# Keys and values of linear attention as three products of high and low terms, with their context in single buffers

### What does this kernel compute?

```python
def forward(queries, keys, values, Wq, bq, Wk, bk, Wv, bv, Wo, bo):   # queries = layernorm(x), keys = values = ctx
    q = (queries @ Wq + bq).reshape(N, L, H, -1)                      # N = 128, L = 128, 256 channels, H = 16 heads
    k = (keys @ Wk + bk).reshape(N, L, H, -1)
    v = (values @ Wv + bv).reshape(N, L, H, -1)
    qp, kp = elu(q) + 1.0, elu(k) + 1.0
    # per head: out[t] = qp[t] . sum over s <= t of kp[s] v[s]
    Z = cumsum(qp, axis=1)
    return (res / Z).reshape(N, L, -1) @ Wo + bo

x = x + forward(layernorm(x), ctx, ctx, ...)
x = x + experts(layernorm(x), ...)     # argmax of a small router picks one of 8 matrices of 256 x 256 for each token
```

### Which lines change?

Keys and values of groups 2 to 31 are no longer one float32 product. Weights and context are each split in a high term, which ScalarE makes by a copy into the rounded 32-bit type (`float32r`), and a low term, the difference, also in that type. A product is then high x high + high x low + low x high, accumulated in PSUM. The weights are split once, on ScalarE and VectorE; the context of a group is split in the step before its keys are made, on ScalarE and GpSimd. Rows of x, the residual and the context have one buffer each; what the first two groups need twice lies in the stage buffer, which is free then. GpSimd's residual bias and product with z, and VectorE's addition to the values, stand at other places in the step.

```diff
+F32R = mybir.dt.float32r
...
-        wk_sb = sb("wk_sb", [P, KC, D])
-        wv_sb = sb("wv_sb", [P, KC, D])
+        wk_parts = [sb(f"wk_{part}", [P, KC, D], F32R) for part in ("high", "low")]
+        wv_parts = [sb(f"wv_{part}", [P, KC, D], F32R) for part in ("high", "low")]
...
-        x_in = sb("x_in", [P, 2, GT, D])
-        x_res = sb("x_res", [P, 2, GT, D])
-        ctxT = sb("ctxT", [P, 2, KC, N])
+        x_in = sb("x_in", [P, GT, D])
+        x_res = sb("x_res", [P, GT, D])
+        ctxT = sb("ctxT", [P, KC, N])
+        ctx_parts = [sb(f"ctx_{part}", [P, KC, N], F32R) for part in ("high", "low")]
...
@@ sync
                     for upcoming in measured_in(j):
-                        sp.wait_ge(s_st1, n(upcoming, 4, -4))
+                        sp.wait_ge(s_st1, n(upcoming, 4))
                         load_rows(upcoming)
                 if norm and group_no(norm) >= AHEAD:
-                    sp.wait_ge(s_v, n(norm, 2, -2))
+                    if group_no(norm) == AHEAD:
+                        sp.wait_ge(s_v, 2)
+                    else:
+                        sp.wait_ge(s_clow, n(norm, k=-AHEAD))
                     load_context(norm)
                 if attend:
-                    if group_no(attend) >= 2:
-                        added = held(sp, n(attend, 2, -2))
-                        sp.wait_ge(s_const, POOL_MADE)
-                        sp.wait_ge(s_x1, added)
-                    sp.dma_start(x_res[:, slot(attend), :, :], of_x(attend)).then_inc(s_xr[slot(attend)], 16)
+                    if group_no(attend) >= 1:
+                        sp.wait_ge(s_x1, n(attend, 2))
+                    sp.dma_start(x_res[:, :, :], of_x(attend)).then_inc(s_xr[slot(attend)], 16)
...
@@ gpsimd
                 if attend:
-                    pool.wait_ge(s_zinv, n(attend, k=1))
-                    pool.tensor_tensor(z[:, :], z[:, :], u[:, :], ALU.mult).then_inc(s_zprod, 1)
                     scatter(slots_of(j - 1))
-                    if group_no(attend) == 0:
-                        pool.wait_ge(s_wld, WEIGHTS)
-                    pool.wait_ge(s_xr[slot(attend)], 16 * half(attend) + 16)
-                    pool.tensor_tensor(x_res[:, slot(attend), :, :], x_res[:, slot(attend), :, :],
-                                       bias_o[:, :].rearrange("p (o n) -> p o n", o=1).to_broadcast((P, GT, D)),
-                                       ALU.add).then_inc(s_xb, 1)
...
+                if attend:
+                    if group_no(attend) == 0:
+                        pool.wait_ge(s_wld, WEIGHTS)
+                    pool.wait_ge(s_xr[slot(attend)], 16 * half(attend) + 16)
+                    pool.tensor_tensor(x_res[:, :, :], x_res[:, :, :],
+                                       bias_o[:, :].rearrange("p (o n) -> p o n", o=1).to_broadcast((P, GT, D)),
+                                       ALU.add).then_inc(s_xb, 1)
+                if norm and group_no(norm) >= AHEAD:
+                    pool.wait_ge(s_chigh, n(norm, k=1 - AHEAD))
+                    pool.tensor_tensor(ctx_parts[1][:, :, :], ctxT[:, :, :], ctx_parts[0][:, :, :], ALU.subtract)\
+                        .then_inc(s_clow, 1)
+                if project:
+                    pool.wait_ge(s_zinv, n(project, k=1))
+                    pool.tensor_tensor(z[:, :], z[:, :], u[:, :], ALU.mult).then_inc(s_zprod, 1)
...
@@ scalar
+                    if group_no(norm) == AHEAD - 1:
+                        act.activation(wk_parts[0][:, :, :], wk_sb, ACT.Copy).then_inc(s_whigh, 1)
+                        act.wait_ge(s_wv, VALUE_WEIGHTS)
+                        act.activation(wv_parts[0][:, :, :], wv_sb, ACT.Copy).then_inc(s_whigh, 1)
...
                 if norm:
                     first_queries(norm, 1)
+                if norm and group_no(norm) >= AHEAD:
+                    act.wait_ge(s_ctx[slot(norm)], 16 * half(norm) + 16)
+                    act.wait_ge(s_v, n(norm, 2))
+                    act.activation(ctx_parts[0][:, :, :], ctxT[:, :, :], ACT.Copy).then_inc(s_chigh, 1)
...
@@ vector
+            def low_weights():
+                for at, (parts, w) in enumerate(((wk_parts, wk_sb), (wv_parts, wv_sb))):
+                    dve.wait_ge(s_whigh, at + 1)
+                    dve.tensor_tensor(parts[1][:, :, :], w, parts[0][:, :, :], ALU.subtract).then_inc(s_wlow, 1)
...
                 add_bias(extra_slots_of(j))
-                if in_place(project):
-                    keys(project, 0)
                 if attend:
                     dve.wait_ge(s_sb, n(attend, k=1))
                     for t in range(2):
                         masked(sc1[:, 2 + t, :, :, :, :], t, t, s_mb)
                 if in_place(project):
+                    values(project)
+                    keys(project, 0)
                     keys(project, 1)
-                    values(project)
...
@@ tensor
+            def pairs_of_parts(weights, rows):
+
+                for k in range(KC):
+                    for a, b in ((0, 0), (0, 1), (1, 0)):
+                        yield weights[a][:, k, :], rows[b][:, k, :], k == 0 and a + b == 0, k == KC - 1 and a == 1
+
+            def channels_first_parts(dst, weights, rows, h):
+                for w, r, start, stop in pairs_of_parts(weights, rows):
+                    last = pe.matmul(dst, w[:, P * h:P * h + P], r, start=start, stop=stop)
+                return last
+
+            def tokens_first_parts(dst, rows, weights, t):
+                for w, r, start, stop in pairs_of_parts(weights, rows):
+                    last = pe.matmul(dst, r[:, P * t:P * t + P], w, start=start, stop=stop)
+                return last
...
             def keys(group, h):
-                a = slot(group)
                 if h == 0:
-                    pe.wait_ge(s_ctx[a], 16 * half(group) + 16)
-                channels_first(b_a[:, h, :], wk_sb, ctxT[:, a, :, :], h).then_inc(s_k, 1)
+                    pe.wait_ge(s_wlow, 2)
+                    pe.wait_ge(s_clow, n(group, k=1 - AHEAD))
+                channels_first_parts(b_a[:, h, :], wk_parts, ctx_parts, h).then_inc(s_k, 1)
 
             def values(group):
-                a = slot(group)
                 for t in range(GT):
-                    last = tokens_first(b_b[:, t // 2, D * (t % 2):D * (t % 2) + D], ctxT[:, a, :, :], wv_sb, t)
+                    last = tokens_first_parts(b_b[:, t // 2, D * (t % 2):D * (t % 2) + D], ctx_parts, wv_parts, t)
                     if t % 2:
                         last.then_inc(s_v, 1)
```

More of the change, by code:

```diff
@@ L153, in build @@
         sc0 = stage[:, 4 * KC * 512:].rearrange("p (t g h s q) -> p t g h s q", t=GT // 2, g=RG, h=KC, s=2)
+        wk_sb = stage[:, 0:KC * D].rearrange("p (k n) -> p k n", k=KC)
+        wv_sb = stage[:, KC * D:2 * KC * D].rearrange("p (k n) -> p k n", k=KC)
+        ctxT_second = stage[:, 2 * KC * D:2 * KC * D + KC * N].rearrange("p (k n) -> p k n", k=KC)
+        x_in_second = stage[:, 2 * KC * D + KC * N:2 * KC * D + KC * N + GT * D].rearrange("p (t n) -> p t n", t=GT)
         rows2 = sb("rows2", [P, RING, ROW])
@@ L189, in build @@
         s_xs = sem("s_xs")
+        s_whigh = sem("s_whigh")
+        s_wlow = sem("s_wlow")
+        s_chigh = sem("s_chigh")
+        s_clow = sem("s_clow")
         s_q = sem("s_q")
@@ L341, in ahead, with context_of, x_in_of @@
             return norm if norm and group_no(norm) < AHEAD else None
+        def context_of(t):
+            return ctxT_second if group_no(t) == 1 else ctxT
+        def x_in_of(t):
+            return x_in_second if group_no(t) == 1 else x_in
         def of_x(t):
@@ L366, in load_rows @@
             def load_rows(load):
-                sp.dma_start(x_in[:, slot(load), :, :], of_x_tokens(load)).then_inc(s_x[slot(load)], 16)
+                sp.dma_start(x_in_of(load)[:, :, :], of_x_tokens(load)).then_inc(s_x[slot(load)], 16)
             def load_context(norm):
-                sp.dma_start(ctxT[:, slot(norm), :, :], of_ctx(norm)).then_inc(s_ctx[slot(norm)], 16)
+                sp.dma_start(context_of(norm)[:, :, :], of_ctx(norm)).then_inc(s_ctx[slot(norm)], 16)
             def load_first(first, second, third):
                 load_context(first)
-                sp.dma_start(wv_sb[:, :, :], wv.rearrange("(k p) n -> p k n", p=P)).then_inc(s_wv, 16)
+                sp.dma_start(wv_sb, wv.rearrange("(k p) n -> p k n", p=P)).then_inc(s_wv, 16)
                 sp.dma_start(x_T[:, :, :], of_xT(first)).then_inc(s_xT, 16)
@@ L582, in _ @@
         def _(act):
-            act.dma_start(wk_sb[:, :, :], wk.rearrange("(k p) n -> p k n", p=P)).then_inc(s_wk, 16)
+            act.dma_start(wk_sb, wk.rearrange("(k p) n -> p k n", p=P)).then_inc(s_wk, 16)
             for k in range(KC):
@@ L859, in step @@
                                           b_b[:, b, :].rearrange("p (t n) -> p t n", n=D),
-                                          x_res[:, slot(merge), b::2, :], ALU.add).then_inc(s_x1, 1)
```

(31 more changed lines are left out.)

### What did one profiled run look like?

The page is one execution under the profiler, slowest core; times in us unless marked ns, Lnnn a source line. Parts: engine busy times, 40 slices in busy tenths (PEclk is TensorE's granted clock), DMA queues, the critical chain, the costliest instruction groups (busy, mean ns, idle before and its releaser), DMA issues.

```text
span 1078.9 us, 37750 instructions
## 1 busy us (share of the span) xinstructions
PE 1013.4 (94%) x15784; PEld 723.3 (67%) x15784; DVE 883.4 (82%) x1924; ACT 374.8 (35%) x581; POOL 670.6 (62%) x576
## 2 busy tenths in 40 slices
PE   5789999999999999999999999999999999998873
PEld 2356666676777767767777777677777776777663
DVE  5578888789988888889888888998879888988652
ACT  1333333243433333433333334333333343432210
POOL 4343555557666666776666667766666777655665
PEclk9899999999999999999999999999999999999987
DMA  5556443445455445554554445545544455441461
GB/s 180 147 148 215 125 116 105 114 132 160 133 163 158 117 129 156 164 151 137 168 158 126 123 154 164 157 136 164 158 121 128 155 163 141 113 135 42 136 219 42
DMA packets 90920, 152.52 MB, mean 141 GB/s; under 512 B 19325, under 2 KB 57856, under 8 KB 90624
## 3 DMA queue, kind: packets, MB, share of 16 engines
q1 hardware_dynamic: 67184, 107.03, 36.5%
q0 software_dynamic: 12672, 33.84, 8.6%
q10 hardware_dynamic: 10896, 9.25, 2.7%
HBM read 98.20 MB, written 36.13 MB: 125 GB/s over the span
## 4 chain that ended last, share of the span: by engine, by line
PE 82%; DVE 7%; DMA 4%; issue 4%; POOL 2%; ACT 1%; SPq 0%; DVEq 0%; POOLq 0%
PE b_a L1030 26%; PE b_b L1035 18%; PE b_s L1132 9%; PE b_s L1057 5%; PE b_b L1080 5%; PE b_b L1090 5%; PE b_s L1070 3%; PE b_a L1025 3%; PE b_s L1098 2%; PE b_s L1117 2%; DVE stage L734 2%; PE b_b L1132 1%; DMA scales<-rstd 1%; DMA scale<-scales 1%; DVE kp L743 1%
## 5 line engine op out<-in xcount | busy, mean ns | idle before, releaser
L734 DVE TENSOR_TENSOR stage<-b_s,causal 128x1024 f32<-128x1024 f32 x192 | 225.6, 1216 | 11.6 <-PE b_s L1070 6.3
L510 POOL DMA_INDIRECT buckets<-row,place x128 | 142.0, 1109 | 34.2 <-issue 33.0
L517 POOL DMA_INDIRECT out<-rows x116 | 140.6, 1212 | 35.3 <-issue 30.9
L1030 PE MATMUL b_a<-x_T,wq_sb 128*128 128x512 f32 x256 | 129.2, 629 | 11.9 <-POOL x_T L537 6.7
L1030 PE MATMUL b_a<-ctxT,wk_sb 128*128 128x512 f32 x256 | 120.9, 616 | 10.6 <-DMA bias_k<-in_L_xattn_bk 9.2
L1035 PE MATMUL b_b<-wo_sb,attT 128*128 128x256 f32 x512 | 121.5, 392 | 6.5 <-DVE attT L948 6.5
L526 POOL TENSOR_TENSOR onehots<-onehots,onehot 128x32 bf16<-128x32 bf16 x32 | 7.9, 245 | 187.8 <-DVE place L875 187.8
L553 POOL TENSOR_TENSOR x_res<-x_res,bias_o 128x1024 f32<-128x1024 f32 x32 | 106.6, 3330 | 20.3 <-DMA x_res<-in_x 20.1
L1035 PE MATMUL b_b<-wv_sb,ctxT 128*128 128x256 f32 x512 | 118.9, 385 | 0.0
L1132 PE MATMUL b_s<-we_sb,x3T 128*128 x464 | 112.4, 385 | 2.9 <-DVE rows L841 2.2
L602 ACT ACTIVATE ex<-b_a,bias_k 128x512 f32<-128x512 f32 x64 | 44.0, 687 | 201.4 <-PE b_a L1030 187.7
(11 more groups left out here) (134 smaller groups left out, 1784.3 us busy)
## 6 DMA issues: line engine op xcount, KB each, us to landing
x_in<-in_x SPq DMA_DIRECT2D x32, 512.0 KB, 4.1
ctxT<-in_ctx SPq DMA_DIRECT2D x32, 512.0 KB
x_T<-in_xT SPq DMA_DIRECT2D x32, 512.0 KB, 4.5
qsel<-qp SPq DMA_DIRECT2D x256, 64.0 KB, 2.4
x_res<-in_x SPq DMA_DIRECT2D x32, 512.0 KB
rows<-buckets SPq DMA_DIRECT2D x116, 130.0 KB
scale<-scales ACTq DMA_DIRECT2D x32, 256.0 KB, 4.8
stage<-buckets SPq DMA_DIRECT2D x20, 130.0 KB, 3.7
```

The source lines that it names most:

```text
L510: pool.indirect_dma_start(buckets, bass.IndirectOffsetOnAxis(place[:, slot(route), t:t + 1], 0), row[:, slot(route), t, :], None).then_inc ...
L517: pool.indirect_dma_start(out.rearrange("t p n -> (t p) n"), bass.IndirectOffsetOnAxis(rows_of(i)[:, TOKEN:TOKEN + 1].bitcast(U32), 0), ro ...
L734: dve.tensor_tensor(dst.rearrange("p g h s q -> p g (h s) q"), b_s[:, :, 256 * t:256 * t + 256].rearrange("p g (a q) -> p g a q", q=C), ca ...
L1030: last = pe.matmul(dst, w[:, k, P * h:P * h + P], rows[:, k, :], start=(k == 0), stop=(k == KC - 1))
```

### What were the times without the change?

| | before |
|---|---|
| median of 3 runs | 1082.48 us (1080.18 to 1083.11) |
| the profiled execution | 1080.58 us, span 1078.9 us |
| TensorE (PE) busy | 1013.4 us, 94% of the span |
| VectorE (DVE) busy | 883.4 us, 82% |
| GpSimd (POOL) busy | 670.6 us, 62% |
| ScalarE (ACT) busy | 374.8 us, 35% |
| mean granted TensorE clock | 0.98 |
| the chain that ended last | PE 82%, DVE 7%, DMA 4%, issue 4% |

### What did the forecast say?

TensorE was taken to bound the middle of the kernel, in steps of 30.8 us; 1.65 us saved a step, about 50 us in all, gave 1033 us, between 1014 and 1056 us.

### Faster or slower?

Run time went up by 4.5%.

The changed kernel takes 1129.80 us (median of 9 runs, 1124.73 to 1135.75) against 1080.83 us: a ratio of 1.0451, 95% interval 1.0426 to 1.0476. It is slower by 49 us; 1033 us was forecast.

What follows compares the result with a forecast made beforehand.

Steps and rivals of the forecast that it cites:

- The price of the products: Keys and values on TensorE: one cycle a column in the rounded type, 2.6 to 2.9 us for keys, 2.6 to 3.0 for values.
- My strongest way to a slower kernel: Keys and values on TensorE: two cycles a column also in the rounded type, 3.6 us more in 30 steps, 1190 us; slower 0.09.
- what is added runs beside it: Subtraction on GpSimd (at most 3.33 us, busy 20.8 us a step) and copy on ScalarE (busy 11.7) run beside TensorE's work.
- The cap: VectorE's 27.8 us with its own waits leaves little under 28.5 us a step, capping the gain at some 2.2 us.
- the 42 to 65 us: TensorE's saving on keys and values: 1.4 to 2.2 us a step in 30 of the 32 groups.

### Why was the prediction wrong?

The forecast was 1033 us, from shorter keys and values on TensorE; the changed kernel took 1129.8 us, 4.5% more than before.

**The price of the products was right.** I had put an instruction in the rounded type at one cycle a column, 0.21 to 0.24 us for 512 columns and 0.107 to 0.125 us for 256. The trace has 0.24 and 0.126 us (24 in 3.03 us). Keys went from 3.63 to 2.9 us and values from 3.65 to 3.0. My strongest way to a slower kernel, two cycles a column, did not happen.

**The step that failed is "what is added runs beside it".** I weighed GpSimd's work by its busy time, 20.8 us of a step of 30.8, and took the new orders as free, so the sum had no term for them. The main cause of the loss is one of them: GpSimd's product of z with u, which moved from the beginning of the attention's step to the end of the step before. There it runs just when VectorE makes the one-hot of the router. With that product alone put back the changed kernel took 1071.3 us, 58 us less; the same move alone in the kernel before made it 1120.7 us from 1081.6.

**How it costs that much.** GpSimd's product takes 2.35 us. In these traces an operation of VectorE with two inputs in SBUF that starts in the midst of one of GpSimd's 128x1024 operations gets done only when that has ended. In 25 of the 32 steps of the changed kernel the one-hot started in the midst of the product and ended 0.05 us after it, 2.04 to 2.10 us long; in the other seven it took 0.19 us, in one of them beside a scatter of GpSimd. The early steps show it best, as three of GpSimd's operations follow one another there (timeline of the changed kernel; start us, us, engine, line, operation):

```profile
187.68 2.35 POOL L586 TENSOR_TENSOR x_res<-x_res,bias_o 128x1024 f32<-128x1024 f32 x1
189.99 2.33 POOL L591 TENSOR_TENSOR ctx_low<-ctxT,ctx_high 128x1024 fp32r<-128x1024 f32 x1
192.29 2.33 POOL L595 TENSOR_TENSOR z<-z,u 128x1024 f32<-128x1024 f32 x1
```

```profile
187.67 0.18 DVE L997 TENSOR_TENSOR logits<-b_s,bias 128x32 f32<-128x32 f32 x1
187.89 0.19 DVE L1000 TENSOR_REDUCE top<-logits 128x4 f32<-128x32 f32 x1
188.11 1.97 DVE L1002 TENSOR_TENSOR tied<-logits,top 128x32 f32<-128x32 f32 x1
190.11 2.26 DVE L1005 TENSOR_TENSOR logits<-tied,iota_m 128x32 f32<-128x32 f32 x1
192.41 0.18 DVE L1008 TENSOR_REDUCE first<-logits 128x4 f32<-128x32 f32 x1
192.63 2.04 DVE L1012 TENSOR_TENSOR onehot<-iota_m,first 128x32 bf16<-128x32 f32 x1
```

All six are small. The addition that reads PSUM (`b_s`) and the two reductions with one input take 0.18 to 0.19 us in the midst of GpSimd's work. The three with two inputs in SBUF end at 190.08, 192.37 and 194.67, each within 0.06 us of the end of one of GpSimd's three. The Trainium skill states this rule in SBUF — State Buffer, "Who interferes with whom": a DVE (VectorE) instruction with two SBUF inputs contends with a GpSimd instruction that reads SBUF, over a shared port pair that is an exclusive lock, and the order of issue decides which of the two waits. The trace agrees, with 0.19 against 2.04 us. But GpSimd's scatters and its operations of 128x4, of which one takes 1 us, left VectorE's small operations at 0.19 to 0.27 us.

**Such waits were there before, at a place where they did little.** The kernel before lost them in the addition of the keys, which started in the midst of GpSimd's product of z in 30 cases and took 1.73 to 2.04 us in these; it is 1273 ns on average where the changed kernel has 685, some 40 us in all. The change moved them to the one-hot, 53.6 us instead of 6.1 in all. Behind the one-hot come ranks, four expert sums, the residual and the masks, and the next scores wait for them. So 22.5 us of TensorE's idle time is put down to the expert sums, 13.5 us to the one-hot and 12.4 us to the masks. The profile counts the standing still as busy time of VectorE: its 29.9 us in a step are not 29.9 us of work.

**Where the time went.** Of the 46.4 us between the two profiled spans, 24.9 us lie in 24 steps of the middle, about 1 us in each. Another 21.4 us lie in four early steps, in each of which TensorE waits 2.2 to 3.8 us for the one-hot. Each time the granted clock also fell to 0.50, the 1.2 GHz level, for 3.4 to 6.8 us, where the kernel before stayed at 1.00, and keys begun in one of these stretches took 4.48 us instead of 2.9.

**The cap was put at the wrong place.** I held VectorE's busy time, 27.8 us at most, against the step and allowed up to 2.2 us of gain. But from the logits to the masks VectorE works through one list, on which TensorE's scores wait in most steps (in the changed kernel 22 times for the expert sums and 25 times for the masks), and shorter keys only reach that wait sooner. With GpSimd's product of z and residual bias both put back, the three rounded products were worth 25 us (1069.1 us, against 1093.9 with float32 products), not the 42 to 65 us that their durations gave; and the remaining changes without them cost 11 us (1093.9 against 1082.7); which of those costs it stays open.

**A side cause.** In the changed kernel TensorE also stands still in the second half of the late sums, 14.4 us in all, without a releaser in the trace; before each of these stalls of over 0.35 us between 300 and 900 us, a 16 KB load of program had begun, 2.3 to 2.9 us before it ended. Moving the code by 128 instructions, with both GpSimd operations put back, took such stalls from 9.0 to 0.3 us and left the time as it was (1067.7 against 1069.1 us). How much they cost in the changed kernel as it stands wasn't tried.

### What carries over to other kernels?

Before a large operation is moved on GpSimd, list what VectorE does in the same microseconds: if one of those has two inputs in SBUF and lies on the path of the engine that sets the end, the move can cost up to the length of the GpSimd operation in every step, however small the other is (here it is 2.35 us long; with the move alone 24 steps of the kernel before took 774.0 us instead of 741.1, some 1.4 us more each). A VectorE operation that takes ten times longer than others of its shape is the sign, and its place tells whether it matters. A saving on the busiest engine should be followed to the next wait behind it, not multiplied by the number of steps.

### What did the runs show of the hardware that was not expected?

- Three products in the rounded type are faster than one in float32, with the weight load hidden in both: 12 instructions of 512 columns in 2.9 us instead of 8 in 3.63, and 24 of 256 columns in 3.03 us instead of 16 in 3.65. By cycles a quarter less was due; about 0.02 us on top of every instruction left a fifth and a sixth.
- Program code seems to arrive too late at times. In the changed kernel and five of the six kernels of the experiments (all but the one with 128 more instructions), 53 stalls of TensorE of over 0.35 us in the late sums, between 300 and 900 us, all ended 2.2 to 2.9 us after a 16 KB load of program had begun; such loads come about 8 us apart. With 128 more instructions at the head there was none. The kernel before had none either, but with only the product of z moved, and so the same code on TensorE, it had 10 of the 53: the timing of the waits counts as well. That TensorE waits for its code there is inferred; the trace names no releaser.
